# FP4 feed-forward stage: layer norm in feature rows two groups ahead, with the quantisers and the first gate matmuls in another order

## The edit

The FP4 stage takes its layer norm from the helpers that the other stages use: centre, square, column variance, square root, inverse, spread over the partitions, scale, divide and shift, all with features on the partitions, for group i+2 in the body of group i. The shifted rows are transposed to tokens on partitions in PSUM and the input quantiser reads them from there. VectorE quantises the input of group i+1 between the two gated pairs of group i and both hidden pairs after them, with the residual and the norm's inverse between the two halves of the second pair's quantiser. TensorE and ScalarE do the first two tiles of group i+1 at the end of the body of group i. The modulation in rows, its DRAM buffer and both of its DMAs, and the copy of xT through d_xg are gone. One activation with an unused result is added behind each square root.

```diff
 
     k.mod = sb("mod", [P, 2, 6, NB])
-    k.modrows = nc.dram_tensor("modrows", (NB, 2 * E), F32, kind="Internal").ap()
-    k.rows_stored = sem("mod_rows_stored")
...
@@ -205,9 +201,6 @@
-            sp.wait_ge(rows_done, 1)
-            sp.dma_start(k.modrows, rows[:]).then_inc(k.rows_stored, 16)
-            sp.wait_ge(k.rows_stored, 16)
 
         @block.gpsimd
         def _(pool):
...
@@ -238,15 +231,12 @@
-            nc.tensor.matmul(ps_t[0:NB, 2, 0:2 * E], silu_c[1][:], wmod[1][:, 3 * E:5 * E], start=True, stop=True
-                             ).then_inc(rows_ready, 1)
...
@@ -270,9 +260,6 @@
-            dve.wait_ge(rows_ready, 1)
-            nc.vector.tensor_copy(rows[:, 0:E], ps_t[0:NB, 2, 0:E])
-            nc.vector.tensor_scalar(rows[:, E:2 * E], ps_t[0:NB, 2, E:2 * E], 1.0, None, ALU.add).then_inc(rows_done, 1)
...
@@ -293,19 +280,28 @@
-def quantise_to_sum(nc, link, w, am, sc, rs, xn, ex, tt):
-
-
-    p, n = w.shape[0], w.shape[1] // BLK
+def quantise_scale(nc, link, w, am, sc, rs, xn):
+
+
+    p, n = am.shape
     blocks = lambda a: a.rearrange("p (b c) -> p b c", c=BLK)
     link(nc.vector.tensor_reduce(am, blocks(w), X, ALU.max, apply_absolute_value=True))
     link(nc.vector.tensor_scalar(sc, am, 1.0 / 6.0, 1e-12, ALU.mult, ALU.max))
     link(nc.vector.reciprocal(rs, sc))
-    link(nc.vector.tensor_tensor(blocks(xn), blocks(w), bc(rs.unsqueeze(2), [p, n, BLK]), ALU.mult))
+    return nc.vector.tensor_tensor(blocks(xn), blocks(w), bc(rs.unsqueeze(2), [p, n, BLK]), ALU.mult)
+
+
+def quantise_round(nc, link, xn, ex, tt):
 
     link(nc.vector.tensor_scalar(ex.bitcast(U32), xn.bitcast(U32), EXPONENT, None, ALU.bitwise_and))
     link(nc.vector.tensor_scalar(ex, ex, 1.0, MAGIC, ALU.max, ALU.mult))
     return nc.vector.scalar_tensor_tensor(tt, xn, BELOW, ex, ALU.mult, ALU.add)
+
+
+def quantise_to_sum(nc, link, w, am, sc, rs, xn, ex, tt):
+
+    link(quantise_scale(nc, link, w, am, sc, rs, xn))
+    return quantise_round(nc, link, xn, ex, tt)
 
 
...
-        mod = sb("mod", [P, 2, 2, E])
-        shift, scale = mod[:, :, 0, :], mod[:, :, 1, :]
-        sq, var, rstd = sb("sq", [P, E]), sb("var", [P, TILES]), sb("rstd", [P, TILES])
-        xg, xq, xqT = sb("xg", [P, GROUP]), sb("xq", [P, TILES, E]), sb("xqT", [P, GROUP])
+        hT, xq, xqT = sb("hT", [P, GROUP]), sb("xq", [P, TILES, E]), sb("xqT", [P, GROUP])
+        unused = sb("unused", [P, 1])
...
+        ps_col = ps_x[:, 0:TILES]
+        ln = norm_parts(sem, sb, "ln")
...
@@ -1900,39 +1894,30 @@
 
         @block.sync
         def _(sp):
-            def load(i):
-
-                if not isinstance(i, int) or i > 0:
-                    sp.wait_ge(centred, i)
-                sp.dma_start(xg[:], k.xT[:, ds(i * GROUP, GROUP)]).then_inc(x_loaded, 16)
-                if not isinstance(i, int) or i > 0:
-                    sp.wait_ge(xf_done, i + 1)
-                sp.dma_start(mod[:].rearrange("p b s f -> p (b s f)"),
-                             k.modrows[ds(2 * i, 2), :].rearrange("b f -> (b f)").partition_broadcast(P)
...
-            for i in range(3):
-                load(i)
-            with sp.Fori(0, G - 3) as j:
-                load(j + 3)
+            with sp.Fori(0, G) as j:
                 store(j)
-            for i in range(G - 3, G):
-                store(i)
             sp.wait_ge(stored, 16 * G)
...
             def centre(i):
-
-                pe.wait_ge(x_loaded, 16 * (i + 1))
+                norm_centre_pe(nc, k, ln, k.xT[:, ds(i * GROUP, GROUP)], ps_x[:])
+
+            def var(i):
+                norm_var_pe(nc, k, pe, ln, i + 1, ps_col)
+
+            def spread(i):
+                norm_spread_pe(nc, k, pe, ln, i + 1, ps_x[:])
+
+            def turn_h(i):
+                pe.wait_ge(h_ready, i + 1)
                 for t in range(TILES):
-                    last = nc.tensor.matmul(ps_x[:, t * P:(t + 1) * P], xg[:, t * P:(t + 1) * P], k.centre[:],
-                                            start=True, stop=True)
-                last.then_inc(centred, 1)
+                    last = nc.tensor.transpose(ps_x[:, t * P:(t + 1) * P], hT[:, t * P:(t + 1) * P], k.ident[:])
+                last.then_inc(ht_ready, 1)
 
             def turn_x(i):
                 pe.wait_ge(xq_done, i + 1)
@@ -1962,24 +1947,39 @@
                     last = nc.tensor.matmul(ps_o[:], k.f4d[0:m, c, :], hqT[0:m, c, :], start=(c == 0), stop=(c == 2))
                 last.then_inc(o_ready, 1)
 
-            def first_input():
-                centre(0)
-                turn_x(0)
-
-            def body(i, first=False, left=2):
+            def gates(i):
                 pe.wait_ge(xqT_done, i + 1)
                 gate_up(i, 0)
                 gate_up(i, 1)
-                if left:
-                    centre(i + 1)
+
+            def first_input():
+                for f in (centre, var, spread, turn_h, turn_x):
+                    f(0)
+                pe.wait_ge(xqT_done, 1)
+                centre(1)
+                gates(0)
+                for f in (var, spread, turn_h):
+                    f(1)
+
+            def body(i, first=False, left=2):
                 gate_up(i, 2)
                 gate_up(i, 3)
                 if not first:
                     turn_hidden(i - 1, 1)
                     down(i - 1)
-                turn_hidden(i, 0)
                 if left:
                     turn_x(i + 1)
+                    pe.wait_ge(xqT_done, i + 2)
+                if left == 2:
+                    centre(i + 2)
+                if left:
+                    gates(i + 1)
+                if left == 2:
+                    var(i + 2)
+                turn_hidden(i, 0)
+                if left == 2:
+                    spread(i + 2)
+                    turn_h(i + 2)
 
             def finish(i):
...
@@ -1989,14 +1989,19 @@
 
         @block.scalar
         def _(act):
-            ch = Chain(act, asteps, 8)
+            def scale_square(i):
+                act.wait_ge(ln["centred"], i + 1)
+                if not isinstance(i, int) or i > 0:
+                    act.wait_ge(ht_ready, i)
+                norm_scale_act(nc, k, ln, i, ps_x, 1, 1)
+                norm_square_act(nc, act, ln, i + 1, ps_x[:], ln["centred"])
 
             def deviation(i):
-                act.wait_ge(centred, i + 1)
-                for t in range(TILES):
-                    ch.link(nc.scalar.activation(sq[:], ps_x[:, t * P:(t + 1) * P], ACT.Square,
-                                                 accum_out=var[:, t:t + 1]))
-                nc.scalar.activation(rstd[:], var[:], ACT.Sqrt, scale=1.0 / E, bias=k.epsc[:]).then_inc(std_done, 1)
+                norm_std_act(nc, k, act, ln, i + 1, ps_col)
+                nc.scalar.activation(unused[:], k.epsc[:], ACT.Silu)
+
+            def shift(i):
+                norm_shift_act(nc, k, act, ln, i + 1, i, hT, 1, 1, h_ready)
 
             def turn_x(i):
...
@@ -2014,26 +2019,32 @@
                 nc.scalar.copy(hqT[0:m, 2, j * T:(j + 1) * T], ps_h2[0:m, 0:T]).then_inc(hqT_done, 1)
 
             def first_input():
-                ch.start(0)
                 act.sem_inc(hqT_done, 1)
-                for f in (deviation, turn_x):
+                for f in (scale_square, deviation, shift, turn_x):
                     f(0)
-                ch.close()
+                scale_square(1)
+                gate(0, 0)
+                gate(0, 1)
+                deviation(1)
+                shift(1)
 
             def body(i, first=False, left=2):
-                ch.start(i + 1)
-                gate(i, 0)
-                gate(i, 1)
-                if left:
-                    deviation(i + 1)
                 gate(i, 2)
                 gate(i, 3)
                 if not first:
                     turn_hidden(i - 1, 1)
-                turn_hidden(i, 0)
                 if left:
                     turn_x(i + 1)
-                ch.close()
+                if left == 2:
+                    scale_square(i + 2)
+                if left:
+                    gate(i + 1, 0)
+                    gate(i + 1, 1)
+                if left == 2:
+                    deviation(i + 2)
+                turn_hidden(i, 0)
+                if left == 2:
+                    shift(i + 2)
 
             bodies(act, first_input, body, lambda i: turn_hidden(i, 1))
 
@@ -2042,28 +2053,30 @@
             ch = Chain(dve, steps, 64)
             link = ch.link
 
-            def norm(i):
-
-                dve.wait_ge(mod_loaded, 16 * (i + 1))
-                dve.wait_ge(std_done, i + 1)
-                link(nc.vector.reciprocal(rstd[:], rstd[:]))
-                for t in range(TILES):
-                    last = nc.vector.scalar_tensor_tensor(xq[:, t, :], ps_x[:, t * P:(t + 1) * P], rstd[:, t:t + 1],
-                                                          scale[:, t // 2, :], ALU.mult, ALU.mult)
-                link(last)
-                by_sequence = xq[:].rearrange("p (b t) f -> p b t f", b=2)
```

(60 more changed lines are left out.)

## The program it belongs to

```python
def fp4_quant_dequant(x):                      # blocks of 16 along the last dim
    xb = x.reshape(shape[:-1] + (shape[-1] // 16, 16))
    scale = jnp.maximum(jnp.max(jnp.abs(xb), axis=-1, keepdims=True) / 6.0, 1e-12)
    xn = xb / scale
    idx = jnp.searchsorted(_MID, jnp.abs(xn))
    return (_GRID[idx] * jnp.sign(xn) * scale).reshape(shape)

def fp4_linear(x, w):
    return jnp.einsum('bsk,nk->bsn', fp4_quant_dequant(x), fp4_quant_dequant(w))

gate = fp4_linear(x, w_gate)                   # w_gate, w_up: (352, 128)
y = fp4_linear(x, w_up)
h = jax.nn.silu(gate) * y
return fp4_linear(h, w_down)                   # w_down: (128, 352)
...
# layer 1, second half; sb, cb, gb: 128 values for each sequence
h = _layernorm(x, axis=-1) * (1 + cb) + sb
x = x + gb * _L1_ffn_ref(h, L1_ffn_w_gate, L1_ffn_w_up, L1_ffn_w_down)
```

## Where the time went without the edit

| what | value |
|---|---|
| median of three executions | 2236.65 us (2232.67 to 2239.23) |
| the profiled execution, its own time | 2238.9 us |
| span of the profiled execution | 2236.0 us |
| mean granted TensorE clock over the span | 0.939 of full speed |
| granted clock in the last seven of 40 slices (all in the FP4 stage), in tenths | 6 7 8 7 8 8 7 |
| busy over the span: PE, DVE, ACT, POOL | 1897.8, 1715.8, 1224.8, 809.3 us |
| mean of one VectorE product 128x512 with an operand in PSUM (expert stage) | 682 ns |
| ACT_TABLE_LOAD, each | 1283 ns |
| d_htt <- d_htt, d_hex (GpSimd) 128x704, x32 | 53.6 us busy, 1674 ns each |

### Profiler output for the unedited kernel

The page is one execution under the profiler, slowest core; times in us unless marked ns, Lnnn a source line. Parts: engine busy times, 40 slices in busy tenths (PEclk is TensorE's granted clock), DMA queues, the critical chain, the costliest instruction groups (busy, mean ns, idle before and its releaser), DMA issues. The chain is left out here.

```text
span 2236.0 us, 42977 instructions
## 1 busy us (share of the span) xinstructions
PE 1897.8 (85%) x13139; PEld 1329.6 (59%) x13139; DVE 1715.8 (77%) x3616; ACT 1224.8 (55%) x2385; POOL 809.3 (36%) x716
## 2 busy tenths in 40 slices
PE   3775999999879999999999988998989985666666
PEld 2443666666557777777777756666666663444343
DVE  5665888888667787787778747788788784898986
ACT  1443666666556766766766635555555643443442
POOL 0332444444345455555555531111121210344443
PEclk9996999999979999999999989999999996787887
DMA  6665222222100000000000000000000000011110
GB/s 216 161 178 141 86 84 84 84 84 84 29 1 1 1 0 0 0 0 0 0 0 0 1 1 1 0 0 0 0 0 0 0 0 19 28 42 38 38 38 24
DMA packets 112785, 81.91 MB, mean 37 GB/s; under 512 B 13960, under 2 KB 105344, under 8 KB 112096
## 3 DMA queue, kind: packets, MB, share of 16 engines
q1 hardware_dynamic: 109000, 75.05, 11.4%
q10 hardware_dynamic: 3736, 6.25, 0.8%
HBM read 49.77 MB, written 27.30 MB: 34 GB/s over the span
## 5 line engine op out<-in xcount | busy, mean ns | idle before, releaser
L1162 POOL TENSOR_TENSOR b_hidlow<-b_hid,b_hidhigh 128x512 fp32r<-128x512 f32 x272 | 350.9, 1290 | 334.6 <-ACT b_hidhigh L1205 334.6
L889 ACT ACTIVATE a_prob<-a_t 128x512 f32<-128x512 f32 x384 | 208.4, 595 | 117.6 <-PE a_t L771 117.6
L1225 ACT ACTIVATE b_act_g<-b_g 128x512 f32<-128x512 f32 x272 | 162.4, 597 | 166.6 <-PE b_c L1118 163.7
L928 DVE TENSOR_REDUCE a_negmax<-a_s 128x4 f32<-128x1024 f32 (+1 forms) x192 | 231.7, 1218 | 24.0 <-PE a_s L750 24.0
L1336 DVE TENSOR_TENSOR b_gu<-b_act_g,b_u 128x512 f32<-128x512 f32 x256 | 174.6, 682 | 90.5 <-ACT b_act_g L1225 90.3
L704 POOL TENSOR_SCALAR_AFFINE_SELECT a_prob<-a_prob 128x512 f32<-128x512 f32 (+1 forms) x192 | 150.3, 814 | 247.0 <-DVE a_mparts L936 244.2
L1205 ACT CAST b_hidhigh<-b_hid 128x512 fp32r<-128x512 f32 x272 | 167.7, 617 | 45.2 <-DVE b_hid L1345 44.2
L1345 DVE TENSOR_TENSOR b_hid<-b_gu,b_c 128x512 f32<-128x512 f32 x256 | 174.3, 681 | 4.2
L1694 POOL TENSOR_TENSOR c_adtu<-upto,c_adt 128x512 f32<-128x512 f32 x64 | 64.7, 1042 | 262.0 <-DVE c_adt L1773 262.0
L1129 PE MATMUL b_out<-b_hidhigh,b_wdhigh 128*128 128x512 f32 x272 | 154.2, 567 | 1.4 <-POOL b_hidlow L1162 1.4
L1529 PE MATMUL c_p<-wconv,c_hpad 128*128 128x256 f32 x512 | 121.5, 387 | 0.0
(11 more groups left out here) (337 smaller groups left out, 4903.0 us busy)
## 6 DMA issues: line engine op xcount, KB each, us to landing
parts_q<-a_partq SPq DMA_DIRECT2D x128, 128.0 KB, 2.3
a_qst<-parts_q SPq DMA_DIRECT2D x128, 128.0 KB
a_kst<-parts_k SPq DMA_DIRECT2D x256, 48.0 KB
parts_k<-a_partk SPq DMA_DIRECT2D x48, 128.0 KB, 2.4
a_kst<-parts_k SPq DMA_DIRECT2D x128, 32.0 KB
d_xg<-xT SPq DMA_DIRECT2D x16, 256.0 KB, 2.3
d_mod<-modrows SPq DMA_DIRECT2D x16, 256.0 KB, 3.1
out<-xT SPq DMA_DIRECT2D x16, 256.0 KB, 2.1
```

The lines of the kernel that those rows point to most:

```text
L889: nc.scalar.activation(out, src, ACT.Exp, scale=float(HD) ** -0.5).then_inc(exp_done, 1)
L928: nc.vector.tensor_reduce(out, src, X, ALU.max, negate=True).then_inc(max_done, 1)
L1162: nc.gpsimd.tensor_tensor(hidp[1][:, slot, :], hid[:, (p + s) % 2, :], hidp[0][:, slot, :].bitcast(F32), ALU.subtract).then_inc(hlow_done, 1)
L1225: nc.scalar.activation(act_g[:, (p + s) % 2, :], ps_g[(p + s) % 2][:], ACT.Silu).then_inc(silu_done, 1)
```

## Timing with the edit

Run time stayed within half a per cent, up by 0.36%.

The changed kernel takes 2246.72 us (median of 7, 2243.84 to 2248.52) against 2238.98 us for the kernel before: ratio 1.0036, 95% interval 1.0025 to 1.0047. It is slower by 0.36%, where 0.5% faster was forecast. The profiled execution has a span of 2242.1 us, 6.1 more than before.

A forecast was written before the change was run, and what follows sets the result against it. VectorE's order of work was taken to set the FP4 stage's 20.25 us groups. At 19.4 us a group, 15 groups times 0.85 us gave 13 us off, the start about 3 on, net 10 off: 2226 us, range 2203 to 2248.

The forecast's parts named there:

- VectorE's work: FP4 stage, per group: evictions and shift removed, one product added; about 1.4 us less, 16.2 us busy in place of 17.6.
- The waits for the Silu: VectorE no longer waits for the first two tiles' Silu: 33.5 us in 15 groups, 2.2 each, most of which goes.
- The second loop: New order's loop from inverse through down projection, tiles, table load and root: 18.9 us at full clock, 20.6 partly half clock.
- The clock: TensorE's gaps get shorter than 3.11 us, so part of the low clock goes; a group taken as 19.4 us.
- The entry: Longer serial start of the FP4 stage, two norms ahead of the first group: costs about 3 us.
- The strongest way to the other side: Loop through the table load keeps both half-clock stretches: groups 21 us or more, 2252 us in all; slower given 0.25.

The follow-up runs named there:

- the run with nine extra matmuls: Changed kernel plus nine unread matmuls of 160 columns behind the norm's spread in each body, where TensorE stands idle; 2235.89 us, 0.9989 of the kernel before.

## Afterwards

### Why the prediction was wrong

The main cause of the measured outcome: in the steady groups, from which the whole gain was to come, TensorE's half clock costs the changed order as much as it cost the old one, so that they take 20.41 us on average in both kernels; and the stage's entry and end became 8 us longer (4.25 and 4.00 us), which is the loss. The forecast was 2226 us, from 13 us off in the groups and 3 us on at the entry; measured was 2246.72 us, with nothing off in the groups.

What the half clock costs is seen on both sides. With TensorE kept at full clock by matmuls that nobody reads, and VectorE's order of before in the last group alone, the changed kernel's groups took 19.12 us and the kernel 2223.65 us, 0.9937 of the kernel before. But the kernel before has groups of 19.01 us of its own: the three in which the matmuls of its first two tiles ran at full clock. VectorE is busy for 18.22 us of such a group and the rest is short gaps between its instructions, with no wait for another engine. So at full clock the changed order isn't the shorter one either. That the kernel before would take 19.0 us in every group at full clock is my reading of these three groups; a run with all its gaps filled wasn't made.

**VectorE's work: shorter, by less than forecast.** I took it to fall by 1.4 us, from 17.6 to 16.2 us a group. In one whole group of each kernel it is 16.86 us where it was 17.82, and without the low clock 17.34 us where it was 18.22, so 0.9 to 1.0 us less. The division took 680 ns as estimated. Two instructions are longer where they meet GpSimd's: the second pair's scaling takes 1.67 us beside one of 0.89, and the small product ahead of it 0.97 beside 0.19. That is 1.56 us a group; in the kernel before such lengthening came to about 1.2 us (the shift 1.02 us where it was 0.69 alone, two small products 0.53 and 0.71 where they were 0.18). In the timeline the scaling of 1.67 us starts at 2062.48 while GpSimd's product runs from 2062.02 for 1.39 us, and ends 0.74 us after that. The Trainium skill ("SBUF — State Buffer", Who interferes with whom) states that a VectorE instruction with two SBUF inputs and a GpSimd instruction that reads SBUF exclude each other, and that the later one waits for the whole of the other. The trace agrees in the main: 0.74 of the 0.89 us that the scaling takes alone lie behind the end of GpSimd's product.

**The waits for the Silu: they were the half clock's.** I counted 2.2 us a group of VectorE waiting for the Silu of the first two tiles and let most of it go, because the new order does these tiles ahead. The 33.5 us in 15 groups are gone. But they weren't a cost of the old order by itself: in its groups of 21.4 us, with these tiles at half clock, VectorE waits about 1.0 and 1.7 us, and in its groups of 19.01 us not at all. The changed order freed these tiles of the wait, and the half clock fell on the next ones. VectorE now waits 20.6 us for the input's transpose, which I had counted, and 17.1 us for the hidden transposes of the group before, which I had not: its second gated pair writes over the rows that TensorE still has to turn, and these transposes stand behind tiles 2 and 3 on TensorE. At full clock the second wait goes, and 0.93 us a group for the input's transpose stay, as much as the shorter work on VectorE saves.

**The second loop: there, but with other members.** I let it run through the hidden copies, the down projection, the input's transpose, two tiles and a table load, at 18.9 us for full clock. In the changed kernel's trace it runs through tiles 2 and 3 and the hidden transposes straight into VectorE, which then works for 10.6 us up to the inverse, and back by the division, shift and transpose. With Identity in place of the root, so without table loads, the groups kept their length (265.37 us for 13, 265.39 with the change), as the inverse waits in VectorE's order behind the addition to xT, which ends at the same moment as the root. The length at full clock, 19.12 us, is close to the forecast of 18.9 us by luck.

**The clock: the step that failed.** I argued that TensorE's gaps would become shorter than 3.11 us, that part of the low clock would go with them, and gave it 0.5 us a group over the 18.9 us at full clock. The longest gap is 2.89 us, and the mean clock rose from 0.80 to 0.83 only. I had also priced the half clock on the down projection. It moved off that (4.35 and 4.46 us before, 2.85 us after) onto tiles 2 and 3, whose pairs of records take 1.38 us in place of 0.76, and costs 20.41 - 19.12 = 1.3 us a group there, 17 us over 13 groups (265.39 against 248.63 us). So the forecast set a group that was almost free of the half clock against one that carried it, and its difference of 0.85 us a group was the clock's and not the order's. On the down projection the half clock had cost nothing: with matmuls ahead of it in the kernel before it became 1.5 to 1.6 us shorter and the time stayed (1.0007, 0.9997 to 1.0016). The half clock was then on the input's transposes and the first tiles, where VectorE waits for it. The Trainium skill ("TensorE: Matmul & The Clock Gate", What's actually happening) states that the clock has two levels, 1.2 and 2.4 GHz; the trace agrees, with stretches of 0.50 and of 1.00.

**The entry: 4.25 us for 3.** The two norms ahead of the first group were in the sum. With Identity in place of the root, so without the table loads of 1.28 us each around the roots, the entry took 51.28 us, against 54.79 with the change and 50.54 before. So the loads of the changed kernel's entry are worth 3.5 us; the kernel before has some in its entry too, and how much of the 4.25 us is loads and how much the second norm is not shown. In the steady groups the same loads cost nothing. The Trainium skill ("ScalarE: Activation LUTs", What ACT_TABLE_LOAD costs) states 1283 ns for a load and about 1380 ns of draining beside it; the trace agrees with the first, while the load at 2063.74 us starts 0.02 us behind the last Silu and the root follows 0.01 us behind the load, so the drain is not seen here.

**The end: left out.** In the last group there is no input to quantise, and the changed order still puts the first hidden pair behind the second gated pair. The first pair's quantiser, GpSimd's part and transposes no longer run beside the last tiles. The old order in the last body alone brought the end from 40.53 to 36.39 us (36.53 before) and the kernel to 2243.29 us from 2246.72.

The strongest way to the other side that the prediction named was a loop through the table load with the half clock in it, groups of 21 us and 2252 us in all. The half clock was there, the table load was not in the loop. The groups came out shorter than that, and the rest of the loss came from the two ends, one of which wasn't in the sum.

### What to carry to other kernels

Before a wait is counted as the gain of a new order, look whether the same trace has groups at full clock, and whether they have that wait: here they had none, and took 19.01 us. A stretch of half clock costs what waits behind it: when an order is changed, find which matmuls will come after TensorE's longest gap, price them at half clock, and ask who waits for them. A gap that becomes a little shorter (3.11 to 2.89 us) is no reason to take the clock for better. Price entry and end of a pipelined stage by themselves: what is hidden in a steady group (a table load, a quantiser put behind the next tiles) stands open there, and two such items made the whole of this loss.

### What the runs showed of the hardware that I had not expected

The clock also fell with no gap over 1.1 us ahead of it. In the groups of 20.01 to 20.23 us of the run with nine extra matmuls it was at 0.72 and 0.50 while TensorE was at work, after a stretch in which TensorE had been busy for 0.87 of 2 us, with the hidden transposes between gaps of 0.66 and 1.10 us:

```profile
2020.00:2022.00 2.00, 0.87 (x6) 0.62 (x6) 1.73 (x3) 1.97 (x3) 0.39 (x1) 1.00 0.00 0
2022.00:2024.00 2.00, 1.58 (x9) 1.59 (x10) 1.93 (x5) 1.32 (x4) 0.00 (x0) 0.72 0.34 129
2024.00:2026.00 2.00, 2.00 (x9) 2.00 (x9) 1.72 (x4) 0.91 (x2) 1.66 (x1) 0.50 0.01 2
```

Filling the short gaps of 0.6 to 1.1 us as well brought the mean clock to 0.97. In the kernel before, filling one gap only moved the low stretch to the next gap (mean 0.83 in place of 0.80). One kernel in one execution can have groups of 19.01, 20.05 and 21.45 us in turn, with the same instructions in each, by where the low clock falls; the length of one group is then no measure of the order.
